# A graph-convolution kernel: destination rows made per window by TensorE instead of read from a table in DRAM

## The edit

The destination table, its product, its stores and the loads of its rows are gone. In their place SyncE copies, for each pair, 64 columns of the transposed node features (SBUF to SBUF, 128 partitions of 256 bytes) into `x_win`, two steps ahead. TensorE multiplies them with the destination weights into a new PSUM tile and adds the bias with a second product: a bf16 matrix of ones against `bias_b`, which holds the bias split in three bf16 parts on three partitions and zeros elsewhere. ScalarE copies the 64 rows of both pairs from PSUM into `rhs`. The PSUM room comes from `soft_ps`, which has one buffer instead of two, so its logarithm waits for the message of one step back and not two. The halves of `lhs` and `rhs` change places. SyncE stores the source table in one go, the plan's table is read behind it.

```diff
@@ graph_layer: tiles @@
-        sp_tab = sb("sp_tab", [1, ROW + 1], I32)
+        sp_tab = sb("sp_tab", [1, ROW + 1 + AHEAD_W * PAIRS], I32)
+        x_win = sb("x_win", [P, SLOTS, PAIRS, WIN], F32)
...
-        soft_ps = ps("soft_ps", [P, 2, TILES, F], F32)
+        dst_ps = ps("dst_ps", [P, PAIRS, F2], F32)
+        soft_ps = ps("soft_ps", [P, TILES, F], F32)
...
+        def ahead(b, k, j, lead):
+            over = (j + lead) // SLOTS
+            g = group_no(b, k)
+            return (g + over if over else g), (k + over) % BODY, (j + lead) % SLOTS
@@ SyncE @@
-            def load_rows(j, bases):
-                for q in range(PAIRS):
-                    sp.dma_start(rhs[FE:P, j, q, :], d_dram[bass.ds(bases[PAIRS * j + q], WIN), :]
-                                 ).then_inc(d_in[j], 16)
+            def load_windows(j, bases):
+                for q in range(PAIRS):
+                    sp.dma_start(x_win[:, j, q, :], x[:, bass.ds(bases[q], WIN)]).then_inc(x_win_in[j], 16)
...
-            for c in range(8):
-                sp.wait_ge(s_copied, 2 * c + 2)
+            for c in range(STORES):
+                sp.wait_ge(s_copied, min(2 * c + 2, DOUBLES))
                 store_rows(sp, s_dram, s_stage, c, s_out)
+                if c == 3:
+                    for j in range(AHEAD):
+                        load_edges(j, j * STEP)
...
-            for c in range(8, STORES):
-                sp.wait_ge(s_copied, min(2 * c + 2, DOUBLES))
-                store_rows(sp, s_dram, s_stage, c, s_out)
-            for j in range(AHEAD):
-                load_edges(j, j * STEP)
-            for c in range(STORES):
-                sp.wait_ge(d_added, min(2 * c + 2, DOUBLES))
-                store_rows(sp, d_dram, d_stage, c, d_out)
-            for r in range(len(d_stage)):
-                sp.wait_ge(d_out[r], 16 * len(range(r, STORES, len(d_stage))))
+            load_table(at)
+            sp.wait_ge(sp_tab_in, 16)
+            sp.sem_inc(passed, 1)
+            if first:
+                sp.wait_ge(x_in[CHUNKS - 1], 16)
+            else:
+                sp.wait_ge(x_ready, CHUNKS)
+            first_bases = entries(1, AHEAD_W * PAIRS, NPAD - WIN)
+            for j in range(AHEAD_W):
+                load_windows(j, first_bases[PAIRS * j:PAIRS * (j + 1)])
...
                 for j in range(SLOTS):
                     done(sp, s_prod, g, j, SLOTS)
                     sp.sem_inc(passed, 1)
-                    load_rows(j, bases)
+                    done(sp, s_window, g, j, SLOTS - AHEAD_W)
+                    sp.sem_inc(passed, 1)
+                    load_windows((j + AHEAD_W) % SLOTS, bases[PAIRS * j:PAIRS * (j + 1)])
@@ TensorE @@
-            for i in range(2 * DOUBLES):
-                at, which = i % DOUBLES, i // DOUBLES
+            for i in range(DOUBLES):
...
+            def window_rows(b, k, j, lead):
+                g, _, j_of = ahead(b, k, j, lead)
+                done(pe, x_win_in, g, j_of, 0, 16 * PAIRS)
+                done(pe, s_rows, g, j_of, 1)
+                for q in range(PAIRS):
+                    nc.tensor.matmul(dst_ps[0:WIN, q, :], x_win[:, j_of, q, :], t["w_node"][:, layer - 1, 0:F2],
+                                     start=True, stop=False)
+                    ins = nc.tensor.matmul(dst_ps[0:WIN, q, :], t["ones_b"][:, 0:WIN], t["bias_b"][:, layer - 1, :],
+                                           start=False, stop=True)
+                ins.then_inc(s_window[j_of], 1)
...
-                done(pe, d_in, g, j, 0, 16 * PAIRS)
+                done(pe, s_rows, g, j, 0)
...
                     if at := back(b, k, j, SLOTS):
                         window_sum(at[0], at[2])
+                    window_rows(b, k, j, AHEAD_W)
                     product(b, k, j)
@@ ScalarE @@
-                done(act, s_msg, g, j, 2)
-                nc.scalar.activation(soft_ps[:, j % 2], logs[:, j % 2, :, F:F2], ACT.Ln, bias=1.0).then_inc(s_log_s[j], 1)
+                done(act, s_msg, g, j, 1)
+                nc.scalar.activation(soft_ps[:], logs[:, j % 2, :, F:F2], ACT.Ln, bias=1.0).then_inc(s_log_s[j], 1)
...
+            def rows(b, k, j, lead):
+                g, _, j_of = ahead(b, k, j, lead)
+                done(act, s_window, g, j_of, 0)
+                done(act, s_prod, g, j_of, SLOTS)
+                nc.scalar.copy(rhs[0:WIN, j_of], dst_ps[0:WIN]).then_inc(s_rows[j_of], 1)
...
                     gate(g, j)
+                    rows(b, k, j, SLOTS)
@@ VectorE @@
+                then(nc.vector.memset(t["bias_b"][:], 0.0))
+                then(nc.vector.tensor_copy(parts[0], t["bias"][:]))
+                then(nc.vector.tensor_tensor(rest, t["bias"][:], parts[0], ALU.subtract))
...
-            for i in range(DOUBLES):
-                c = i // 2
...
-                nc.vector.tensor_tensor(d_stage[c % len(d_stage)][:, i % 2 * 2:i % 2 * 2 + 2, :],
-                                        table_ps[:, (DOUBLES + i) % 4],
-                                        t["bias"][:, layer - 1, :].unsqueeze(1).to_broadcast([P, 2, F2]), ALU.add
-                                        ).then_inc(d_added, 1)
```

More of the change, by code:

```diff
@@ L40 @@
 AHEAD = 3
+AHEAD_W = 2
 RING = 7
@@ L87, in graph_layer @@
         sum_ps = ps("sum_ps", [P, 2, PAIRS, 2, P], F32)
-        soft_ps = ps("soft_ps", [P, 2, TILES, F], F32)
+        dst_ps = ps("dst_ps", [P, PAIRS, F2], F32)
+        soft_ps = ps("soft_ps", [P, TILES, F], F32)
         table_ps = pre_ps[:].rearrange("p r k f -> p (r k f)").rearrange("p (b w f) -> p b w f", w=2, f=F2)
-        rows_of = lambda a: a.rearrange("p s k f -> p (s k f)").rearrange("p (w f) -> p w f", f=F2)
         s_stage = [pre[:, r, :, 0:F2] for r in range(RING)]
-        d_stage = [logs[:, 0], logs[:, 1], rows_of(msg[:, 0:2]), rows_of(msg[:, 2:4]), rows_of(hot[:])]
         x_in, bias_in, rhs_in = each("x_in", CHUNKS), sem("bias_in"), sem("rhs_in")
@@ L97, in graph_layer @@
         x_ready = sem("x_ready")
-        tables_done, s_copied, d_added = sem("tables_done"), sem("s_copied"), sem("d_added")
-        s_out, d_out = each("s_out", len(s_stage)), each("d_out", len(d_stage))
+        tables_done, s_copied, s_out = sem("tables_done"), sem("s_copied"), each("s_out", len(s_stage))
         planned, zeroed = sem("planned"), sem("zeroed")
@@ L102, in graph_layer @@
         ends_in, base_in = each("ends_in", BODY), each("base_in", BODY)
-        edge_in, d_in = each("edge_in", RING), each("d_in")
+        edge_in, x_win_in = each("edge_in", RING), each("x_win_in")
+        s_window, s_rows = each("window_done"), each("rows_copied")
         src_in = [each(f"src_in_{k}_") for k in range(BODY)]
@@ L115, in graph_layer @@
             flagged, totalled, plan, fast_ready = sem("flagged"), sem("totalled"), sem("plan_chain"), sem("fast_ready")
+            split, bias_split = sem("bias_parts"), sem("bias_split")
             eps_added, rooted, bn_done, shifted = sem("eps_added"), sem("rooted"), sem("bn_done"), sem("shifted")
@@ L130, in graph_layer @@
             cnt = sb("cnt", [P, NPAD // P], F32)
-        s_dram, d_dram = t[f"s_dram{layer}"], t[f"d_dram{layer}"]
+        s_dram = t[f"s_dram{layer}"]
         table = t["table_dram"]
@@ L182, in store_rows @@
                          stage[c % len(stage)][:, 0:n, :]).then_inc(out[c % len(stage)], 16)
+        x = t["x_t"] if first else t["x1_t"]
         @block.sync
@@ L215, in load_table @@
             def load_table(row):
-                sp.dma_start(sp_tab[:], table[bass.ds(row, ROW + 1)].rearrange("(a c) -> a c", a=1)
-                             ).then_inc(sp_tab_in, 16)
+                sp.dma_start(sp_tab[:], table[bass.ds(row, ROW + 1 + AHEAD_W * PAIRS)].rearrange(
+                    "(a c) -> a c", a=1)).then_inc(sp_tab_in, 16)
             def load_ends(block_no, k):
@@ L244, in _ @@
             at = sp.value_load(t["choice"][:, 1:2], min_val=0, max_val=GENERAL_AT * ROW)
-            load_table(at)
             for k in range(EARLY):
                 load_base(at + k * ROW, k)
-            for c in range(8, STORES):
-                sp.wait_ge(s_copied, min(2 * c + 2, DOUBLES))
-                store_rows(sp, s_dram, s_stage, c, s_out)
-            for j in range(AHEAD):
-                load_edges(j, j * STEP)
-            for c in range(STORES):
-                sp.wait_ge(d_added, min(2 * c + 2, DOUBLES))
-                store_rows(sp, d_dram, d_stage, c, d_out)
-            for r in range(len(d_stage)):
-                sp.wait_ge(d_out[r], 16 * len(range(r, STORES, len(d_stage))))
+            load_table(at)
[8 more added lines that the diff above has]
+                load_windows(j, first_bases[PAIRS * j:PAIRS * (j + 1)])
             def one(b, k):
@@ L263, in one @@
                 blk, = entries(0, 1, GROUPS - 1)
-                bases = entries(1, GPAIRS, NPAD - WIN)
-                blk_next, = entries(1 + GPAIRS, 1, GROUPS - 1)
```

(89 more changed lines are left out.)

## The computation

```python
def _cgconv(x, src, dst, edge_attr, Wf, bf, Ws, bs, gamma, beta, rmean, rvar):
    z = jnp.concatenate([x[dst], x[src], edge_attr], axis=-1)
    msg = jax.nn.sigmoid(z @ Wf + bf) * jax.nn.softplus(z @ Ws + bs)
    summed = jax.ops.segment_sum(msg, dst, num_segments=n)
    cnt = jax.ops.segment_sum(jnp.ones((dst.shape[0],), x.dtype), dst, num_segments=n)
    out = summed / jnp.maximum(cnt, 1.0)[:, None]
    out = (out - rmean) * jax.lax.rsqrt(rvar + BN_EPS) * gamma + beta
    return out + x
# x is 6250 x 128, 100000 edges sorted by dst, edge_attr 100000 x 64, all float32
h = _cgconv(x, src, dst, edge_attr, ...layer 1...)
h = _cgconv(h, src, dst, edge_attr, ...layer 2...)
return _layernorm(x + h, axis=-1)
```

## The kernel as it stood

| | before |
|---|---|
| time, median of 3 | 2146.34 us |
| profiled execution: own time, span | 2146.69 us, 2144.9 us |
| granted TensorE clock, mean | 0.836 |
| TensorE, VectorE, ScalarE, GpSimd busy | 1563.2, 1708.9, 1377.5, 1524.3 us |
| DMA moved | 403.53 MB, mean 188 GB/s |
| gathers of layer 1, first and last start | 42.32, 1034.18 us |
| gathers of layer 2, first and last start | 1096.53, 2088.39 us |

### Its profile

How to read it: one execution, slowest core, us unless ns; L and a number is a source line. 1 busy time by engine, 2 the same in 40 slices (tenths; PEclk the granted TensorE clock), 3 DMA queues, 4 the chain that set the end, 5 groups by cost and what they waited for, 6 DMA issues and landing times. The chain is left out here.

```text
span 2144.9 us, 34158 instructions
## 1 busy us (share of the span) xinstructions
PE 1563.2 (73%) x7507; PEld 1289.0 (60%) x7507; DVE 1708.9 (80%) x3576; ACT 1377.5 (64%) x2083; POOL 1524.3 (71%) x1590
## 2 busy tenths in 40 slices
PE   8577777777777777777567787777777777777773
PEld 7466666666656666566456666556665665565562
DVE  4699878888888788888648998788777887878777
ACT  4577666666666666666416777666666666666664
POOL 4777777777777777777347777777777777777770
PEclk9899888778888888888688888888878888888875
DMA  9766666666666666666487666666666666666652
GB/s 332 244 194 196 185 181 183 185 178 188 180 185 180 185 185 181 184 185 179 130 298 210 189 194 193 179 187 185 180 186 186 183 184 184 183 185 181 185 154 61
DMA packets 261125, 403.53 MB, mean 188 GB/s; under 512 B 74818, under 2 KB 158138, under 8 KB 260951
## 3 DMA queue, kind: packets, MB, share of 16 engines
q0 software_dynamic: 75392, 205.80, 33.3%
q1 hardware_dynamic: 184070, 194.43, 29.5%
q10 hardware_dynamic: 1490, 1.72, 0.2%
HBM read 372.11 MB, written 29.64 MB: 187 GB/s over the span
## 5 line engine op out<-in xcount | busy, mean ns | idle before, releaser
L340 POOL DMA_INDIRECT pre<-s_rows,ends x1568 | 1503.6, 959 | 522.7 <-issue 512.0
L384 PE MATMUL pre_ps<-rhs,lhs 128*128 128x256 f32 x3136 | 1004.7, 477 | 458.6 <-DVE pre L586 421.1
L384 PEld LDWEIGHTS pre_ps<-rhs,lhs 128*128 128x128 f32 x3136 | 702.0, 234 | 607.6 <-issue 492.6
L444 ACT ACTIVATE pre<-pre 128x512 f32<-128x512 f32 x392 | 246.9, 630 | 671.4 <-DVE pre L586 670.3
L586 DVE TENSOR_TENSOR pre<-pre_ps,pre 128x1024 f32<-128x1024 f32 x392 | 480.2, 1225 | 231.0 <-DMA pre<-s_rows,ends 203.3
L394 PEld LDWEIGHTS sum_ps<-hot,msg 128*128 128x128 f32 x3136 | 483.1, 220 | 179.3 <-issue 142.6
L394 PE MATMUL sum_ps<-hot,msg 128*128 128x64 f32 x3136 | 482.5, 299 | 70.0 <-DVE sums L606 68.4
L449 ACT ACTIVATE logs<-pre 128x1024 f32<-128x1024 f32 x392 | 414.3, 1057 | 12.4
L570 DVE TENSOR_SCALAR lhs<-lhs,base_f,part 64x256 f32<-64x256 int32 x784 | 309.4, 438 | 45.9 <-issue 33.3
L597 DVE TENSOR_TENSOR msg<-soft_ps,logs 128x512 f32<-128x512 f32 x392 | 271.1, 691 | 15.0
L590 DVE SCALAR_TENSOR_TENSOR soft_ps<-pre,soft_ps 128x512 f32<-128x512 f32 x392 | 268.7, 685 | 1.9 <-ACT soft_ps L457 1.8
(11 more groups left out here) (64 smaller groups left out, 205.1 us busy)
## 6 DMA issues: line engine op xcount, KB each, us to landing
lhs<-dge_and_destination_cols SPq DMA_DIRECT2D x398, 256.0 KB
rhs<-d_rows SPq DMA_DIRECT2D x784, 64.0 KB
pre<-s_rows,ends POOLq DMA_INDIRECT x1568
s_rows<-pre SPq DMA_DIRECT2D x24, 512.0 KB, 5.0
d_rows<-logs SPq DMA_DIRECT2D x12, 512.0 KB, 8.3
d_rows<-msg SPq DMA_DIRECT2D x8, 512.0 KB, 9.0
out<-y_out SPq DMA_DIRECT2D x12, 256.0 KB, 2.3
d_rows<-hot SPq DMA_DIRECT2D x4, 512.0 KB, 8.7
```

The lines of the kernel that those rows point to most:

```text
L340: nc.gpsimd.indirect_dma_start(pre[:, slot(k, j), i, 0:F2], None, s_dram, bass.IndirectOffsetOnAxis(ap=ends[:, k, j * TILES + i, 0:1], axis=0)
L384: ins = nc.tensor.matmul(pre_ps[:, j % 2, i, :], lhs[:, slot(k, j), i * P:(i + 1) * P], rhs[:, j, i // 2, :], start=True, stop=True)
L444: nc.scalar.activation(pre[:, at, :, F2:3 * F], pre[:, at, :, F:F2], ACT.Abs).then_inc(s_abs[j], 1)
```

## Measured

The edit saved 1.1% of the run time.

The changed kernel takes 2122.27 us, the median of 6 runs (2121.18 to 2123.92), against 2146.83 us for the kernel before beside it: 24.6 us less, a ratio of 0.9886 (95% interval 0.9873 to 0.9899).

The account below looks back on a forecast made before the run. GpSimd's gathers were taken to bound the loops, about 1985 of 2145 us, unchanged. Earlier gather starts (9 us) and vanished ring stalls (0.7 and 4.1 us) gave about 14 us less: 2132 us, range 2123 to 2149.

Parts of the forecast that it names:

- In the loops it can only lose.: Both edge loops: the change leaves GpSimd's gather stream alone, 5.05 us a step, so no gain is possible there.
- The start of the gathers: Ahead of the loops: without destination stores and the late source stores, gathers start 4 to 5 us earlier, 9 us together.
- The stalls on a full ring: GpSimd's stalls on the ring of seven, 0.7 us in layer 1 and 4.1 in layer 2, go away.
- TensorE's and ScalarE's new work hides under the gathers: In the loops: TensorE's added 1.2 us a step (about 4.4 at full clock) and ScalarE's 0.59 us copy cost nothing.
- the bias's two bf16 products: TensorE in the loops: two added bf16 products per step, estimated at 0.2 us together.
- The rival: Loops: TensorE bounds at clock 0.85, 5.3 us a layer 1 step, 196 steps lose 50 us; chance of slower 0.15.
- The sum: Ahead of the loops: earlier gather starts of 9 us plus ring stalls of 0.7 and 4.1 us, about 14 us gained.

## Looking back

### Why the prediction was right about the direction and short on the size

The main cause of the measured 24.6 us is in two equal parts, both on GpSimd, which issues the gathers of source rows and bounds both loops. Its idle time before them shrank by 12.1 us, from 522.7 to 510.6, because the destination table and its stores are gone from ahead of the loops and SyncE stores the source table in one go. Its busy time in the 1568 gather instructions shrank by 12.1 us as well, from 1503.6 to 1491.5. About half of that comes with the exchange of the partition halves of `lhs` and `rhs`: with the halves put back alone it was 1497.8 us. By which of the instructions that the exchange moves it acts is not shown.

- **"In the loops it can only lose."** This is the step that failed: the gathers' cost in the loops was taken as fixed, and it fell by 12.1 us. The prediction took the gathers as fixed at their measured pace, because the change does not touch the line that issues them. But their mean of 959 ns stood above a median of 946, and that surplus, some 20 us over 1568 gathers (1503.6 less 1568 times 0.946), was open to be won. The exchange of the halves got no term in the sum. Exchanged alone in the kernel before it gave 8.0 us (2138.81 against 2146.82); put back alone in the changed kernel it took 6.5 us away (2128.74 against 2122.27), with the gathers' busy time at 1497.8 us and not 1491.5. The Trainium skill, "SBUF — State Buffer", section "SBUF: two separate sides", has VectorE, while it runs an instruction in a two-port performance mode, lock GpSimd out of a pair of ports that both use, so that GpSimd cannot write the descriptors of its DMAs. No run here shows in which mode VectorE's one-hot instruction (it marks each edge's destination in `lhs`) runs. That 98 of 133 long gathers of the kernel before overlap one would fit; but past the first 100 us 541 gathers overlap one in their first 946 ns, and 281 of these take no more than 950 ns. That the half of the partitions matters, the page does not say, and here it does. In the upper half the one-hot instruction is longer, 418 ns against 399, and where it follows the additions into `sums` it starts 33 ns after their end and not 84 ns before it. Whether this, or another operand that changed its half, holds up the gathers was not tested, and why the lower half is the better one was not found.
- **The start of the gathers, forecast 9 us earlier in both layers together.** The mechanism was right and the size too large: 3.7 and 2.9 us, 6.7 in all. The idle time before the first gather fell from 20.5 to 16.5 us in layer 1. With the old order of SyncE's stores put back the changed kernel took 2.7 us more; the kernel before without its destination table, with rows of the source table loaded instead, took 8.2 us less, the stalls included.
- **The stalls on a full ring, forecast 0.7 and 4.1 us.** Right: the trace of the kernel before has them at 0.72 and 4.14 us over the usual gap, and they are gone both from the changed kernel and from the one that only lacks the table.
- **TensorE's and ScalarE's new work hides under the gathers.** Right, and for the reason given. TensorE is busy 823.0 us of 940 in the loop, about 4.4 us a step as forecast, at a granted clock of 0.98, so mostly at 2.4 GHz. With the new products left out of the loop its clock was 0.84 and the old products took 1003.9 us, as before the change (1004.7) and not 795.3; the kernel took 1.8 us more, not less, which is hardly clear of noise. One term was small: the bias's two bf16 products, put at 0.2 us a step, take 277 ns each by their records, and it cost nothing. ScalarE is busy 719.6 us of 940. The rival, that TensorE becomes the bound at a clock of 0.85 and the time ends near 2182 us, needed the clock to stay low; with TensorE's waits filled it rose instead. (Its price counted 196 steps of one layer; both layers run the same loop, so in full it was about 100 us.)
- **The sum.** Forecast 14 us ahead of the loops, measured 11.5 there (6.7 and 4.9, rounded apart), and 12.1 in the gathers that the sum did not have. With the first alone the time would have been about 2135 us, inside the range. The total came within 1 us of the range's lower end by luck, since half of it has a source that the sum did not have.

What adds up from single edits is 8.0 us for the halves (6.5 where they were put back), 8.2 for the table that is gone and 2.7 for the order: 18.9. Column copies in place of row loads gave 2.4 us, not clear of nothing (0.9979 to 1.0002), and TensorE's new products 1.8, hardly clear of noise. The remaining 1.5 us, and how the other half of the gathers' gain is shared among these, stays open: runs of the kernel before lie between 2143.42 and 2150.17 us, further apart than these terms are large.

### What to carry to other kernels

When an engine that bounds a loop only issues work, compare the mean and the median of its instructions: a surplus of the mean says that some of them are held up, and here part of it was won without touching the issuing line. List every operand whose place a diff moves, partitions too, and price it, or test it alone; it takes one run. And extra TensorE work in gaps that used to be waits can be nearly free: here the loop's granted clock rose from 0.85 to 0.98 with it, and the work that was there before took 795.3 us and not 1004.7.

### What the runs showed of the hardware

- The same VectorE instruction (64 partitions of 256 elements, int32 in, float32 out, in place) has a median of 418 ns on partitions 64 to 127 and 399 or 400 ns on 0 to 63, in two pairs of kernels that differ only in the exchange of the halves of `lhs` and `rhs`.
- In the same two pairs, behind an instruction on all 128 partitions (the additions into `sums`, 269 places in each trace), it starts 33 ns after the end of that one on the upper half and 84 ns before its end on the lower half. VectorE's busy time is 1708.9 against 1659.5 us in one pair and 1686.1 against 1635.5 in the other.
- ScalarE's copy of 64 partitions of 512 float32 from PSUM has a median of 577 ns into partitions 64 to 127 and 563 ns into 0 to 63.
- GpSimd's indirect DMA instructions have a median of 946 ns in all these kernels, and some take up to 1204 ns (1367 once). With the halves exchanged, that VectorE instruction in the lower one, 38 or 39 fewer of the 1568 are over 1.0 us (138 to 99, 96 to 58).
- The granted TensorE clock of the loop was 0.85 where TensorE waited 421.1 us for VectorE ahead of its 3136 products. It was 0.98 where new products stood in these waits; 61.7 us of them were left, and 126.7 us of waits for ScalarE ahead of the new products came in. With the new products left out of that same kernel the waits were 444.4 us and the clock 0.84.
